# Spectral attention block with a grouped-routing feed-forward: reordered ScalarE work, paired spreads with two added products, and key transposes ahead of the others

## The edit

In the attention part, ScalarE computes the exponentials of the scores before the last two copies of V. TensorE runs two products of 512 columns, whose result nobody reads, ahead of its wait for the attention weights, and then takes spreads in pairs, each followed by two output projections. On ScalarE one copy of y moves behind two imaginary parts. In the router, groups 2 and 3 are modulated by VectorE alone (before: half each by ScalarE and VectorE), and VectorE's first maximum moves ahead. `bias(3)` moves behind `logits(2)`. Transposes of the probabilities are split: four that the keys need go first, with a semaphore of their own, and the other two of each group follow once the keys of that group are copied.

```diff
--- before.py
+++ after.py
@@ -70,8 +70,9 @@
 W_Q, W_K, W_V, W_O, W_L, W_ALL = 0, P, 2 * P, 3 * P, 4 * P, 4 * P + 1
 T_AT = (0, 2 * HALF + NRE[0])
 T_ALL = 4 * HALF + NRE[0]
-CHANNEL_MOD = (4, 8, 10, 12)
-CHANNEL_MOD_DVE = (0, 0, 2, 4)
+KEEP_BUSY = 2
+CHANNEL_MOD = (4, 8, 8, 8)
+CHANNEL_MOD_DVE = (0, 0, 4, 8)
 
 
 def token_order():
@@ -370,6 +371,7 @@
         rexp = sem("rexp")
         prob_ready = sem("prob_ready")
         prob_tr = sem("prob_tr")
+        keys_tr = sem("keys_tr")
         probt_ready = sem("probt_ready")
         cmp_done = sem("cmp_done")
         cnt_mm = sem("cnt_mm")
@@ -676,14 +678,21 @@
                     act.wait_ge(prod_ready, i - 1)
                 nc.scalar.copy(kf[:, i % 2, 0:NRE[i % 2]], bank[i % 4][:, 0:NRE[i % 2]]).then_inc(k_kept, 1)
                 sum_part(2 + i // 4, i // 2 % 2, i % 2)
-            for i in range(2 * B):
+
+            def keep_v(i):
+
                 b, par = i // 2, i % 2
                 n = NRE[par]
                 act.wait_ge(v_mm, i + 1)
                 nc.scalar.copy(vf[:, b, par * NRE[0]:par * NRE[0] + n], bank[i % 4][:, 0:n]).then_inc(v_kept, 1)
+
+            for i in range(2 * B - 2):
+                keep_v(i)
             act.wait_ge(smax_ready, 1)
             nc.scalar.activation(attn[:, 0:NF], masked[:, :], ACT.Exp, bias=hstat[:, 1:2],
                                  scale=1.0 / (DH ** 0.5 + 1e-8), accum_out=hstat[:, 2:3]).then_inc(exp_ready, 1)
+            keep_v(2 * B - 2)
+            keep_v(2 * B - 1)
             act.wait_ge(qmean_mm, 1)
             nc.scalar.activation(qmean[:, :, :], bank[4][:, 0:2 * B].rearrange("p (r b) -> p r b", b=B), ACT.Copy,
                                  scale=1.0 / NF).then_inc(qmean_ready, 1)
@@ -704,16 +713,16 @@
             for i in range(6):
                 imaginary(i)
             keep_y(0)
-            keep_y(2)
             imaginary(6)
             imaginary(7)
+            keep_y(2)
             keep_y(4)
             keep_y(6)
 
             def modulate(g):
 
                 act.wait_ge(tr_mm, g + 1)
-                for b in range(B if g < 2 else 2):
+                for b in range(B):
                     part = slice(2 * P * (b % 2), 2 * P * (b % 2 + 1))
                     nc.scalar.activation(batch(h2t, g, b), in_bank(g, b)[:, part].rearrange("p (s q) -> p s q", s=2),
                                          ACT.Identity, scale=camod[:, 1, b:b + 1],
@@ -742,10 +751,8 @@
             normalise(FOLDS + 2, lns, (2, 2 + AH))
             modulate(1)
             normalise(FOLDS + 3, lns, (3, 3 + AH))
-            modulate(2)
             load_table(ACT.Exp)
             exponents(0)
-            modulate(3)
             exponents(1)
             exponents(2)
             exponents(3)
@@ -1078,7 +1085,7 @@
 
             def modulate(g):
                 dve.wait_ge(tr_mm, g + 1)
-                for b in range(2, B):
+                for b in range(B):
                     part = slice(2 * P * (b % 2), 2 * P * (b % 2 + 1))
                     v.tensor_scalar(batch(h2t, g, b), in_bank(g, b)[:, part].rearrange("p (s q) -> p s q", s=2),
                                     camod[:, 1, b:b + 1], mods[:, 3, b:b + 1], ALU.mult, ALU.add).then_inc(h2_dve, 1)
@@ -1102,17 +1109,17 @@
 
             def make_keys(g):
 
-                dve.wait_ge(prob_tr, g + 1)
+                dve.wait_ge(keys_tr, g + 1)
                 v.tensor_copy(interleaved(keys, g)[:, :, 0, :],
                               turn_bank[g][:, 0:CH // 2].rearrange("p (n w) -> p n w", w=WIDE)
                               ).then_inc(keys_made, 1)
 
             for a in range(AH):
                 block_out(a)
+            largest(0)
             modulate(2)
-            largest(0)
+            largest(1)
             modulate(3)
-            largest(1)
             largest(2)
             normalise(0)
             largest(3)
@@ -1489,6 +1496,10 @@
                start=False, stop=True, skip_group_check=True).then_inc(qmean_mm, 1)
 
 
+            pe.wait_ge(v_kept, 5)
+            for _i in range(KEEP_BUSY):
+                mm(bank[0][:, :], sel_sb[:, S_EXP:S_EXP + P], sel_sb[:, S_EXP:S_EXP + CH], start=True, stop=True)
+            pe.wait_ge(v_kept, 2 * B)
             pe.wait_ge(nsel_ready, 1)
             pe.wait_ge(sel_ready, 1)
             pe.wait_ge(attn_ready, 1)
@@ -1520,13 +1531,13 @@
 
             spread_heads(0)
             spread_heads(1)
-            for i in range(B):
+            for i in range(0, 2 * B - 2, 2):
                 spread_heads(i + 2)
+                spread_heads(i + 3)
                 project_out(i)
-            spread_heads(2 * B - 2)
-            spread_heads(2 * B - 1)
-            for i in range(B, 2 * B):
-                project_out(i)
+                project_out(i + 1)
+            project_out(2 * B - 2)
+            project_out(2 * B - 1)
 
             pe.wait_ge(ld_tabi, 16)
             pe.wait_ge(y_fixed, 1)
@@ -1572,18 +1583,26 @@
                               stop=(j == 7), skip_group_check=True)
                 last.then_inc(logit_mm, 1)
 
+            def turn_part(out_, g, q):
+
+                return nc.tensor.transpose(out_, prob[:, AH * q + g, :, :].rearrange("p h e -> p (h e)"), ident)
+
             def turn_probs(g):
                 pe.wait_ge(prob_ready, g + 1)
                 if g == 0:
                     pe.wait_ge(h2_act, CHANNEL_MOD[-1])
                     pe.wait_ge(h2_dve, CHANNEL_MOD_DVE[-1])
-                for q in range(4):
-                    nc.tensor.transpose(turn_bank[g][:, P * q:P * (q + 1)],
-                                        prob[:, AH * q + g, :, :].rearrange("p h e -> p (h e)"), ident)
+
+                n = P // WIDE
                 for q in range(2):
-                    n = P // WIDE
-                    last = nc.tensor.transpose(interleaved(keys_ps, g)[:, n * q:n * (q + 1), 1, :],
-                                               prob[:, AH * (2 + q) + g, :, :].rearrange("p h e -> p (h e)"), ident)
+                    turn_part(turn_bank[g][:, P * q:P * (q + 1)], g, q)
+                    last = turn_part(interleaved(keys_ps, g)[:, n * q:n * (q + 1), 1, :], g, 2 + q)
+                last.then_inc(keys_tr, 1)
+
+            def turn_rest(g):
+                pe.wait_ge(keys_made, g + 1)
+                for q in range(2, 4):
+                    last = turn_part(turn_bank[g][:, P * q:P * (q + 1)], g, q)
                 last.then_inc(prob_tr, 1)
 
             inverse(0)
@@ -1600,12 +1619,15 @@
             bias(1)
             logits(1)
             bias(2)
-            bias(3)
             turn_in(3)
             logits(2)
+            bias(3)
             logits(3)
-            for g in range(AH):
+            turn_probs(0)
+            for g in range(1, AH):
                 turn_probs(g)
+                turn_rest(g - 1)
+            turn_rest(AH - 1)
 
             def product3(out_, w_hi, w_lo, m_hi, m_lo, alone=True):
```

## What the kernel has to compute

```python
h = layernorm(x) * (1 + ca) + sa
q, k, v = proj(h)                       # 16 heads of 8
qf, kf, vf = rfft(q), rfft(k), rfft(v)  # over L = 1024: 513 frequencies
idx = top_k(abs(qf).mean(-1), 64)
attn = softmax((qf.real * kf.real).sum(-1)[idx] / sqrt(8))
out_freq = qf.mean(frequencies), at idx: attn * vf.real
x = x + ga * (irfft(out_freq) @ Wo + bo)
h = layernorm(x) * (1 + cb) + sb
scores = softmax(h @ Wr + br)           # 4096 tokens x 64 experts
# every expert's scores are sorted; groups of 64 ranks; the best groups in total are kept
fs = keep_best_groups(scores) / (sum + 1e-6)
y = (silu(h @ Wup + bup) * (h @ Wgate + bgate) * fs) @ Wdown + fs @ bdown
x = x + gb * y
```

## The kernel as it stood

| | |
|---|---|
| time, median of 3 runs | 467.03 us (466.56 to 467.41) |
| the profiled execution's own time | 469.68 us |
| its span in the trace | 467.9 us |
| TensorE busy | 423.9 us (91%) |
| VectorE busy | 400.7 us (86%) |

### Its profile

One profiled execution on the slowest core, in us unless ns is written; L12 is line 12 of the kernel. 1 busy time (PEld: TensorE's weight loads), 2 busy tenths in 40 slices (PEclk: granted clock), 3 DMA queues, 4 the chain that ended last, 5 costly groups with the idle time before them and its releaser, 6 DMA issues.

```text
span 467.9 us, 5139 instructions
## 1 busy us (share of the span) xinstructions
PE 423.9 (91%) x1632; PEld 283.8 (61%) x1632; DVE 400.7 (86%) x781; ACT 261.8 (56%) x402; POOL 259.9 (56%) x123
## 2 busy tenths in 40 slices
PE   2889998999859999999999999989659999899995
PEld 2564457545747777777777777766525656565563
DVE  5996676499779999999999999997999779997782
ACT  4228743224877887788778877763535234442421
POOL 0000217500026898889888988883637764776652
PEclk9989997999969999999999999997959999999999
DMA  8723000000049444444445777300049987992003
GB/s 261 282 108 112 1 0 2 0 1 0 1 125 235 179 181 180 180 181 179 181 179 224 271 269 269 136 0 0 2 141 317 312 309 237 346 329 77 0 1 90
DMA packets 26221, 69.01 MB, mean 147 GB/s; under 512 B 2769, under 2 KB 11601, under 8 KB 25426
## 3 DMA queue, kind: packets, MB, share of 16 engines
q1 hardware_dynamic: 21696, 66.56, 39.9%
q10 hardware_dynamic: 4498, 2.12, 1.6%
HBM read 37.21 MB, written 29.36 MB: 142 GB/s over the span
## 4 chain that ended last, share of the span: by engine, by line
DVE 51%; PE 34%; issue 7%; ACT 4%; POOL 3%; DMA 1%; SPq 0%; DVEq 0%; ACTq 0%; POOLq 0%
PE keys_ps L1681 9%; DVE keys_ps L1152 6%; DVE keys L1156 5%; DVE keys_ps L1153 5%; DVE keys L1155 5%; PE keys_ps L1540 4%; POOL hid_lo L590 3%; PE keys_ps L1675 3%; DVE keys_ps L1134 3%; DVE keys L1135 2%; PE keys_ps L1676 2%; PE keys_ps L1677 2%; PE keys_ps L1410 2%; DVE hid L1322 2%; PE wide_ps L1516 2%
## 5 line engine op out<-in xcount | busy, mean ns | idle before, releaser
L574 POOL TENSOR_TENSOR held<-silu,gate 128x1024 f32<-128x1024 f32 x56 | 134.4, 2406 | 32.6 <-ACT gate L777 28.2
L590 POOL TENSOR_TENSOR hid_lo<-hid,hid_hi 128x1024 fp32r<-128x1024 f32 x31 | 73.7, 2382 | 42.4 <-ACT hid_hi L825 42.4
L774 ACT ACTIVATE silu<-wide_ps,cols_sb 128x1024 f32<-128x1024 f32 x64 | 71.6, 1119 | 35.1 <-PE wide_ps L1614 35.1
L777 ACT ACTIVATE gate<-wide_ps,cols_sb 128x1024 f32<-128x1024 f32 x64 | 71.6, 1118 | 18.5 <-PE wide_ps L1614 18.5
L825 ACT ACTIVATE hid_hi<-hid 128x1024 fp32r<-128x1024 f32 x31 | 32.8, 1058 | 71.9 <-DVE hid L1322 67.8
L1681 PE MATMUL keys_ps<-hid,wdown_sb 128*128 128x512 f32 x132 | 64.8, 617 | 7.5 <-DVE hid L1322 7.5
L1322 DVE TENSOR_TENSOR hid<-back,wide_ps 128x1024 f32<-128x1024 f32 x49 | 57.8, 1214 | 10.4 <-issue 9.8
L1612 PE MATMUL wide_ps<-h2hi,wup_hi 128*128 128x512 f32 x128 | 57.7, 451 | 2.2 <-ACT probt L735 2.2
L1612 PE MATMUL wide_ps<-h2hi,wgate_hi 128*128 128x512 f32 x128 | 52.0, 406 | 0.0
L1614 PE MATMUL wide_ps<-h2lo,wup_hi 128*128 128x512 f32 x128 | 51.6, 403 | 0.0
L1613 PE MATMUL wide_ps<-h2hi,wup_lo 128*128 128x512 f32 x128 | 51.6, 403 | 0.0
(11 more groups left out here) (257 smaller groups left out, 846.5 us busy)
## 6 DMA issues: line engine op xcount, KB each, us to landing
spill<-held SPq DMA_DIRECT2D x52, 512.0 KB, 2.7
back<-spill SPq DMA_DIRECT2D x52, 512.0 KB, 4.4
x_sb<-in_x SPq DMA_DIRECT2D x8, 256.0 KB, 5.4
tabi_sb<-in_tabi SPq DMA_DIRECT2D x1, 2048.0 KB, 11.6
gated<-probt SPq DMA_DIRECT2D x4, 512.0 KB, 7.5
out_y<-res ACTq DMA_DIRECT2D x16, 128.0 KB, 2.0
w_raw<-in_wup SPq DMA_DIRECT2D x1, 1024.0 KB, 4.8
w_raw<-in_wgate SPq DMA_DIRECT2D x1, 1024.0 KB, 7.1
```

Source lines behind the costliest of these rows:

```text
L574: nc.gpsimd.tensor_tensor(product_at(q).rearrange("p s c -> p (s c)"), silu[:, q % 2], gate[:, q % 2], ALU.mult).then_inc(pair_made, 1)
L590: nc.gpsimd.tensor_tensor(hid_lo[:, j % 2], hid[:, q % RING], hid_hi[:, j % 2].bitcast(F32), ALU.subtract).then_inc(low_made, 1)
L774: nc.scalar.activation(silu[:, q % 2], wide_ps[0][:, :], ACT.Silu, bias=cols_sb[:, V_UP + k:V_UP + k + 1]).then_inc(silu_ready, 1)
L777: nc.scalar.activation(gate[:, q % 2], wide_ps[1][:, :], ACT.Identity, bias=cols_sb[:, V_GATE + k:V_GATE + k + 1]).then_inc(gate_kept, 1)
```

## Expected

Two serial stretches on the chain of waits, which afterwards runs through VectorE's sort, were taken to bound the kernel: attention 1.6 us, router 2.0 to 2.4, sum 3.6 to 4 of 467.03, giving 463.2 us, range 460.0 to 466.3.

## On the chip

Faster: a run takes 0.93% less time than it did.

The changed kernel takes 462.31 us, median of 4 runs (461.72 to 462.82), where the kernel before took 466.79 us beside it. The ratio is 0.9907, with a 95% interval of 0.9888 to 0.9927: 4.3 us less, from 3.4 to 5.2.

What follows compares the result with a forecast made beforehand.

Steps and rivals of the forecast that it cites:

- two serial stretches: Attention and router, both on the chain of waits: 1.6 us and 2.0, perhaps 2.4 us saved, shifting the rest of the kernel.
- The attention term: Attention, up to the end of the spreads: net 1.6 us saved, mostly if TensorE's clock holds near 1.0 instead of 0.53.
- the weights would come about 1.25 us sooner: Attention: exponentials placed ahead of the last V copies on ScalarE save about 1.25 us on the weights.
- the products would hide most of it: Attention: two added products take about 1.7 us of TensorE, so spreads start only some 0.4 us earlier.
- what pairing the spreads would take back: Attention: pairing gives back part of the gain from TensorE's busy 5.2 us shrinking towards 3; no separate size stated.
- The forecast wait: Attention, end of spreads: VectorE's and ScalarE's work for a pair and the y copies bound the end; no size stated.
- The router term: Router: 1.4 us up to the last exponentials plus 0.5 us behind the last normalisation, together 2.0 us, perhaps 2.4.
- ScalarE would run without a gap: Router, up to the last exponentials: ScalarE loses two modulations of about 1 us each, 1.4 us come out.
- 0.4 for the maximum: Router: VectorE takes over the modulations, and its later third maximum gives back 0.4 us.
- splitting the transposes of the probabilities: Router, behind the last normalisation: four transposes instead of six ahead of the key copy save 0.5 us more.
- The way to the other side: Clock stays half through spreads, pairs make engines wait, later clock drops eat router's gain: 467.5 us; chance of slower 0.07.

## Afterwards

### Why the prediction was right in the sum, and which of its terms were off

The forecast was 463.2 us, with 3.6 to 4 us from two serial stretches that pass on what they save. The kernel took 462.31 us, 4.3 us less than before (3.4 to 5.2), and the trace has 3.59 us up to the first merge of the sort: 2.21 in the attention stretch (from VectorE's maximum over the masked scores to the first product of the inverse) and 1.38 in the router (from there to the first merge). The sum held, in part by luck: its two terms were off by 0.6 us each, in opposite directions.

**The main cause, and the largest single part, is TensorE's clock over the spreads, held up by two products that fill idle time.** In the kernel before, TensorE had nothing to do from 69.1 to 71.2 us, while ScalarE and VectorE made the weights, and in that time its granted clock fell to half. Two windows of the kernel before (us; busy us and instructions of PE, PEld, DVE, ACT, POOL; TensorE's clock):

```profile
69.30:70.50 1.20, 0.00 (x0) 0.00 (x0) 0.85 (x3) 0.31 (x3) 0.00 (x0) 0.89 0.00 0
72.00:76.00 4.00, 2.96 (x14) 2.66 (x14) 2.06 (x5) 1.31 (x3) 3.92 (x2) 0.50 0.00 0
```

The first window's mean of 0.89 puts the fall at about 70.2 us (1.00 for a share of 0.78, then 0.50), some 1.1 us after the last product ended at 69.08, and TensorE had been busy for 4.08 of the 4.10 us up to 69.10. The work of 71.2 to 76 us then ran at 0.50. With the two products added and nothing else, the clock was 1.00 there and the stretch took 16.60 us, not 18.17; the ratio of that kernel's time to the time before was 0.9960 (0.9931 to 0.9989). With the products taken out of the changed kernel the clock was 0.51 from 70.5 to 76 us and the stretch took 17.77 us, not 15.96. So they are worth 1.6 us by themselves and 1.8 us in the changed kernel, of 2.2. Eight kernels were profiled once each: the clock from 71 to 77 us was 1.00 in the six with the products and 0.50 in the two without. The time of the changed kernel without them, 463.0 us and a ratio of 0.9898 (0.9861 to 0.9935), can't be told from the changed kernel's, so the 1.8 us rest on the traces alone. The Trainium skill, page "TensorE: Matmul & The Clock Gate", section "What's actually happening", describes the clock as a gate whose default is the lower of two levels and that activity opens. The trace agrees: 0.50 and 1.00 are the two levels that whole windows show, 1.2 and 2.4 GHz.

**The attention term was too small: 1.6 us forecast, 2.21 measured.** That the weights would come about 1.25 us sooner was right (1.28), and so was that the products would hide most of it. The spreads started 0.2 us sooner, measured from the maximum of the scores, where 0.4 was forecast; from there to the inverse the kernel needs 11.7 us by the chain of waits, not 13.7. The step that missed is what pairing the spreads would take back, about 1 us by the forecast's own numbers (0.4 us sooner, 5.2 us shrinking towards 3, 1.6 net). The forecast wait does appear: TensorE is idle for 0.73 us until ScalarE has copied a y. But on balance pairing takes nothing: with the spreads one by one again, the y copies in the order of before and everything else changed, the stretch took 16.16 us, so pairing gives 0.2 us. With the exponentials of the scores behind all copies of V again it took 16.38 us, so their early place gives 0.4 us.

**The router term was too large: 2.0 us forecast, 1.38 measured.** The step that failed is that ScalarE would run without a gap, with 1.4 us saved up to the last exponentials. ScalarE's load of the exponential table did come 0.9 us sooner, as ScalarE's part of the third group's modulation was gone from ahead of it, and so was its part of the fourth group's behind it, worth another 0.9. (The forecast called them about 1 us each; with 0.4 taken off, its 1.4 us fits 0.9 each.) But the exponentials are written to two buffers, so those of the third group wait until VectorE has normalised the first group, and on VectorE that now stands behind eight modulation instructions and three maxima, where it was four and three. In the timeline the first exponential of that group starts at 123.93 us behind 0.74 us of idle time that the normalisation ended, where the forecast had put 0.4 for the maximum. From the first product of the inverse to the end of the last exponentials the kernel needs 46.64 us, not 47.60: 0.96 us. What follows, to the first merge, went from 3.37 to 2.95 us. The forecast had 0.5 for this, from splitting the transposes of the probabilities so that only the four that the keys need go first. That 0.4 holds at half clock, at which both profiles ran there. With the clock at 1.00 the split is worth 0.2 us: 1.73 us from the probabilities to the key copy with six transposes ahead of it, 1.51 with four.

**The way to the other side did not come.** The forecast's case for a slower kernel needed a clock that stays at half through the spreads, and the trace has 1.00. Later falls of the clock did shift, but in the changed kernel's favour. TensorE counts for the threshold search of the sort, and between its second and third count it runs a half unit of up and gate products. That took 5.66 us before, in a stretch with a clock of 0.60, and 3.12 us after, which is 2.5 us of the 7.0 us between the two profiled spans. The profiled run of before is not a typical one: it took 469.68 us at a mean clock of 0.958. Of the 42 runs of that kernel beside the experiments, eight were like it (469.2 to 471.4 us, mean clock 0.954 to 0.958), and the other 34 took 465.8 to 468.1 us at 0.963 to 0.977. That the 34 lack this very fall is likely, but not shown. In the eight profiles this half unit took 5.66 and 5.56 us in the two kernels in which TensorE had waited 1.97 and 2.27 us for the first count (the kernel before, and it with the attention part of the change alone), 3.87 us in one that had waited 1.59, and 3.12 or 3.13 us in the five that had waited 0.66 to 1.54. Whether the router change, which brings the sort forward, removes this fall regularly stays open. It isn't needed for it: the kernel before with the two products alone has the old router, had waited 1.00 us, and took 3.13 us. The medians differ by 4.3 us and the stretches by 3.6, but the interval holds 3.6 as well.

### What to carry to other kernels

Where one engine's short serial chain leaves TensorE idle ahead of a stretch that it then bounds, read the granted clock of that stretch first: filling the idle time with two products nobody reads gave 1.6 us here, more than the reordered exponentials (0.4 us) or the pairs (0.2 us) did. Take such a gain by stretches between points that are the same work in both traces, since a fall of the clock elsewhere moved one profiled span by 2.5 us. When a step is moved to another engine, follow the buffers as well as the queues: the second engine's longer list came back as a 0.74 us wait on a double buffer.

### What the hardware did that was not expected

In the kernel before, the granted clock went to half about 1.1 us into an idle time, although TensorE had been busy almost without a break ahead of it (4.08 of 4.10 us). In the changed kernel TensorE waits for VectorE between the first two spreads and the next, for 1.24 us with the products and for 1.24 us with them taken out. The clock did not fall in that wait when the products stood ahead of it (1.00 from 71.2 to 77.4 us). Without them, behind a wait of 0.82 us for the weights, it was 0.51 from 70.5 to 76 us.

The same router code of before took 50.16 us with a clock of 1.00 at its end and 50.97 and 51.04 us with 0.50 there. Which of the two came differed between kernels whose code there is the same, so one profile can put such a stretch 0.8 us off.
